# Self-attention scores in row tiles of 32 partitions, with the causal mask of the exponentials done by a GpSimd select

**Profile.** One profiled execution on the slowest core, in us unless ns is written; L12 is line 12 of the kernel. 1 busy time (PEld: TensorE's weight loads), 2 busy tenths in 40 slices (PEclk: granted clock), 3 DMA queues, 4 the chain that ended last, 5 costly groups with the idle time before them and its releaser, 6 DMA issues. The chain is left out here.

```text
span 1686.4 us, 23150 instructions
## 1 busy us (share of the span) xinstructions
PE 1427.9 (85%) x8983; PEld 893.6 (53%) x8983; DVE 946.2 (56%) x2227; ACT 671.4 (40%) x1285; POOL 148.8 (9%) x146
## 2 busy tenths in 40 slices
PE   5789777799699778988799688988394999998898
PEld 4456444556356444644456444645243566665676
DVE  4667464754766746766566746665545344444333
ACT  2465322322555336544455436543242333333211
POOL 0033000000041002400041002300000000000000
PEclk9899887999899879999999989999696999998999
DMA  3000001000000000000000000000002000000000
GB/s 125 39 9 2 1 1 75 22 36 1 4 17 1 1 18 19 2 1 18 8 13 1 2 17 19 2 1 18 11 42 102 1 1 1 1 1 1 1 1 13
DMA packets 5428, 27.23 MB, mean 16 GB/s; under 512 B 656, under 2 KB 3024, under 8 KB 4560
## 3 DMA queue, kind: packets, MB, share of 16 engines
q1 hardware_dynamic: 5328, 25.79, 4.2%
HBM read 25.26 MB, written 0.52 MB: 15 GB/s over the span
## 5 line engine op out<-in xcount | busy, mean ns | idle before, releaser
L599 DVE TENSOR_REDUCE minus_max<-ps 128x2 f32<-128x256 f32 (+1 forms) x320 | 249.2, 820 | 102.3 <-PE ps L591 102.2
L881 ACT ACTIVATE scratch<-ps 128x512 f32<-128x512 f32 (+1 forms) x480 | 220.2, 540 | 176.7 <-PE ps L804 176.5
L863 POOL TENSOR_TENSOR k_head<-stacks,consts 128x512 f16<-128x512 f16 x140 | 144.8, 1039 | 942.4 <-POOLq L80 465.8
L589 PE MATMUL ps<-k_head,stacks 128*128 128x128 f16 (+3 forms) x640 | 164.6, 311 | 15.5 <-POOL k_head L863 11.2
L802 PE MATMUL ps<-stacks,k_head 128*128 128x512 f16 (+3 forms) x640 | 162.2, 308 | 4.7 <-DVE stacks L912 3.9
L1023 PEld LDWEIGHTS ps<-weights,hidden 128*128 128x128 f32 x1216 | 143.6, 192 | 26.4 <-issue 23.4
L1023 PE MATMUL ps<-weights,hidden 128*128 128x128 f32 x1216 | 144.2, 275 | 1.9 <-DVE hidden L1076 1.9
L591 PE MATMUL ps<-masks 128*128 128x128 bf16 x640 | 131.3, 225 | 0.0
L804 PE MATMUL ps<-masks 128*128 128x128 bf16 x640 | 124.4, 223 | 0.0
L1076 DVE TENSOR_TENSOR hidden<-hidden,ps 128x512 f32<-128x512 f32 x88 | 60.3, 687 | 109.6 <-ACT hidden L1056 109.6
L262 PE MATMUL ps<-consts,xn 128*128 128x128 f32 x152 | 39.6, 429 | 91.8 <-DVE xn L204 49.3
(11 more groups left out here) (277 smaller groups left out, 2369.1 us busy)
## 6 DMA issues: line engine op xcount, KB each, us to landing
weights<-in_l3f SPq DMA_DIRECT2D x1, 4184.0 KB, 12.4
weights<-in_l2a SPq DMA_DIRECT2D x5, 707.5 KB, 4.6
weights<-in_l1f SPq DMA_DIRECT2D x1, 3076.0 KB, 10.3
weights<-in_l2b SPq DMA_DIRECT2D x4, 768.5 KB, 4.2
weights<-in_l0f SPq DMA_DIRECT2D x1, 2756.0 KB, 9.3
weights<-in_l3x SPq DMA_DIRECT2D x1, 2126.0 KB, 7.8
weights<-in_l0x SPq DMA_DIRECT2D x1, 2114.0 KB, 9.8
weights<-in_l2f SPq DMA_DIRECT2D x1, 1616.5 KB, 6.9
```

Of the source, the lines that this page charges most:

```text
L589: nc.tensor.matmul(out[:, 0:(i + 1) * P], core.q_stack[:, c, b * S + i * P:b * S + (i + 1) * P], core.k_head[:, (u % 2) * HPC + 2 * pair + ...
L599: return core.nc.vector.tensor_reduce(core.minus_max[:, u % 2, i, first:first + HROWS + 1:HROWS], banks[:, :, 0:(i + 1) * P], AX.X, ALU.ma ...
L863: nc.gpsimd.tensor_tensor(core.k_head[:, (u % 2) * HPC + j, :], core.k_stack[:, c, b * S:(b + 1) * S], core.consts["stack_rows"][:, j:j + ...
L881: nc.scalar.activation(core.head_probs[:, (u % 2) * HPC + j, at:at + w], ps[:, bank, 0:w], ACT.Exp, scale=float(HD) ** -0.5).then_inc(exp_ ...
```

**Timings so far.**

| | before |
|---|---|
| time, median of 3 (lowest, highest) | 1692.38 us (1690.32, 1695.45) |
| span of the profiled execution | 1686.4 us |
| PE, PEld busy | 1427.9 us (85%), 893.6 us (53%) |
| DVE, ACT, POOL busy | 946.2 us (56%), 671.4 us (40%), 148.8 us (9%) |

**Reference program.**

```python
def self_attention(x, wq, wk, wv, wo):          # x: (2, 512, 128), H = 16, hd = 8
    q = (x @ wq).reshape(b, s, H, hd)
    k = (x @ wk).reshape(b, s, H, hd)
    v = (x @ wv).reshape(b, s, H, hd)
    scores = jnp.einsum('bqhd,bkhd->bhqk', q, k) / np.sqrt(hd)
    scores = jnp.where(jnp.tril(jnp.ones((s, s), bool)), scores, -1e30)
    attn = jax.nn.softmax(scores, axis=-1)
    return jnp.einsum('bhqk,bkhd->bqhd', attn, v).reshape(b, s, d) @ wo
```

**Modification.** In the scores both ways, a matmul now contracts only the 32 rows of its head, placed in that head's row tile of the array by `tile_position`; the masked key copies and `stack_rows` are gone. The mask of the row scores is built from four matmuls of 32 rows for each head in place of one of 128 rows; the transposed scores get no mask, and after the exponentials GpSimd sets the part above the diagonal to zero, four heads at a time for one key tile. The transposed scores go by piece first and head second, through three banks in turn; the maxima's transposes use one of these banks. The first group of the row scores of unit u+1 is computed in unit u, the groups come in another order of head pairs and query tiles, and all values come after the maxima's transposes, in key tile order 0, 1, 3, 2. The diff, cut to its core (declarations, loads and an index of the masks are left out):

```diff
@@ -578,23 +578,38 @@
 TILE_ORDER = (0, 3, 2, 1)
+GROUP_PAIRS = (0, 1, 0, 1, 1, 0, 1, 0)
+GROUP_TILES = tuple(TILE_ORDER[GROUP_PAIRS[:g].count(GROUP_PAIRS[g])] for g in range(GROUPS))
+def head_rows(j):
+    return slice(HROWS * j, HROWS * (j + 1))
...
     nc = core.nc
-    b, c, pair, i = u // NC, u % NC, g // NTB, TILE_ORDER[g % NTB]
+    b, c, pair, i = u // NC, u % NC, GROUP_PAIRS[g], GROUP_TILES[g]
     for k in range(2):
-        out = banks[:, k, :]
-        nc.tensor.matmul(out[:, 0:(i + 1) * P], core.q_stack[:, c, b * S + i * P:b * S + (i + 1) * P],
-                         core.k_head[:, (u % 2) * HPC + 2 * pair + k, 0:(i + 1) * P], start=True, stop=False)
-        last = nc.tensor.matmul(out[:, i * P:(i + 1) * P], core.masks[:, 0, :], core.masks[:, 1, :], start=False, stop=True)
+        j = 2 * pair + k
+        nc.tensor.matmul(banks[:, k, 0:(i + 1) * P], core.q_stack[head_rows(j), c, b * S + i * P:b * S + (i + 1) * P],
+                         core.k_stack[head_rows(j), c, b * S:b * S + (i + 1) * P], start=True, stop=False,
+                         tile_position=(HROWS * j, 0))
+    for r in range(P // HROWS):
+        for k in range(2):
+            j = 2 * pair + k
+            last = nc.tensor.matmul(banks[:, k, i * P + HROWS * r:(i + 1) * P], core.row_masks[head_rows(j), 0, r, :],
+                                    core.row_masks[head_rows(j), 1, r, HROWS * r:P], start=False,
+                                    stop=(r == P // HROWS - 1), tile_position=(HROWS * j, 0))
     return last
...
-    pair, i = g // NTB, TILE_ORDER[g % NTB]
+    pair, i = GROUP_PAIRS[g], GROUP_TILES[g]
     first = ONE_ROW + 2 * pair * HROWS
@@ -613,7 +628,7 @@
     with core.stage() as (block, (product, parts_ready, whole_ready, high_ready, low_ready, stacked, out_by_scalar,
-                                  out_by_vector, v_ready, v_out, keys_masked, rows_ready, max_ready, *_)):
+                                  out_by_vector, v_ready, v_out, rows_ready, max_ready, *_)):
         def row_banks(g):
@@ -658,16 +673,16 @@
                                      stop=True).then_inc(stacked, 1)
-                    if t >= 2:
-                        g = (t - 2) * NC + c
-                        if g == 0:
-                            pe.wait_ge(keys_masked, HPC)
-                            emptied(pe, 0)
-                        elif g == 1:
-                            pe.wait_ge(low_ready, 4)
-                        else:
-                            pe.wait_ge(max_ready, g - 1)
-                        row_scores(core, 0, g, row_banks(g)).then_inc(rows_ready, 1)
+                    if t >= 2 and c % 2 == 1:
+                        for g in ((t - 2) * NC + c - 1, (t - 2) * NC + c):
+                            if g == 0:
+                                emptied(pe, 0)
+                                emptied(pe, first_key_stack)
+                            elif g == 1:
+                                pe.wait_ge(low_ready, 4)
+                            else:
+                                pe.wait_ge(max_ready, g - 1)
+                            row_scores(core, 0, g, row_banks(g)).then_inc(rows_ready, 1)
@@ -732,10 +747,6 @@
                     evacuate(dve, n)
-            emptied(dve, first_key_stack)
-            for j in range(HPC):
-                nc.vector.tensor_scalar(core.k_head[:, j, :], core.k_stack[:, 0, 0:S], core.consts["stack_rows"][:, j:j + 1],
-                                        None, ALU.mult).then_inc(keys_masked, 1)
             low(3)
@@ -753,13 +764,16 @@
     nc, ps = core.nc, core.ps
-    ident, ident_b = core.consts["ident"], core.masks[:, 0, :]
-    mask_cols = core.masks[:, 2, :]
-    PLACE = {0: (4, 0, 0), 1: (5, 0, S), 3: (5, S - P, 2 * S - P), 2: (6, 0, 2 * S)}
-    PIECES = ((4, (0,), 0, S), (5, (1, 3), S, S), (6, (2,), 2 * S, S // 2))
-    with core.stage() as (block, (keys_masked, rows_ready, max_ready, max_turned, max_added, scores_ready, exp_ready,
+    ident = core.consts["ident"]
+    PLACE = {0: (0, 0), 1: (0, S), 3: (S - P, 2 * S - P), 2: (0, 2 * S)}
+    PIECES = (((0,), 0, S), ((1, 3), S, S), ((2,), 2 * S, S // 2))
+    TILES = len(PIECES) * HPC
+    FIRST_BANK, N_BANKS = 4, 3
+    GROUP_AFTER = {1: 1, 2: 2, 4: 3, 5: 4, 7: 5, 8: 6, 10: 7, 11: GROUPS}
+    KEY_TILES = (0, 1, 3, 2)
+    with core.stage() as (block, (rows_ready, max_ready, max_turned, max_added, scores_ready, exp_ready, masked,
                                   attended_raw, raw_out, raw_turned, rsum_ready, attended_ready, landed,
@@ -769,57 +783,58 @@
+        def group(u, g):
+            return (u - 1) * GROUPS + g
+        def row_banks(n):
+            return ps[:, 2 * (n % 2):2 * (n % 2) + 2, :]
...
             def maxima(u, g):
-                n = (u - 1) * GROUPS + g
-                if g == 0:
-                    pe.wait_ge(keys_masked, HPC * u)
-                    pe.wait_ge(max_added, u)
+                n = group(u, g)
                 if n >= 2:
                     pe.wait_ge(max_ready, n - 1)
-                row_scores(core, u, g, ps[:, 2 * (n % 2):2 * (n % 2) + 2, :]).then_inc(rows_ready, 1)
+                row_scores(core, u, g, row_banks(n)).then_inc(rows_ready, 1)
...
                     pe.wait_ge(max_ready, GROUPS * u)
+                    pe.wait_ge(exp_ready, TILES * u - N_BANKS + 1)
                 for i in range(NTB):
-                    last = nc.tensor.transpose(ps[:, 0, i * P:(i + 1) * P], core.minus_max[:, u % 2, i, :], ident)
+                    last = nc.tensor.transpose(ps[:, FIRST_BANK, i * P:(i + 1) * P], core.minus_max[:, u % 2, i, :], ident)
                 last.then_inc(max_turned, 1)
-            def scores(u, j, pieces):
+            def scores(u, k):
+                b, c, j = u // NC, u % NC, k % HPC
+                n = u * TILES + k
+                if k == 0:
+                    pe.wait_ge(max_added, u + 1)
+                if n >= N_BANKS:
+                    pe.wait_ge(exp_ready, n - N_BANKS + 1)
+                for kt in PIECES[k // HPC][0]:
+                    col, _ = PLACE[kt]
+                    w = S - kt * P
+                    last = nc.tensor.matmul(ps[:, FIRST_BANK + n % N_BANKS, col:col + w],
+                                            core.k_stack[head_rows(j), c, b * S + kt * P:b * S + (kt + 1) * P],
+                                            core.q_stack[head_rows(j), c, b * S + kt * P:(b + 1) * S], start=True, stop=True,
+                                            tile_position=(HROWS * j, 0))
+                last.then_inc(scores_ready, 1)
+            def values(u):
                 b, c = u // NC, u % NC
-                if j == 0 and 0 in pieces:
-                    pe.wait_ge(max_added, u + 1)
-                for piece in pieces:
-                    bank, tiles, _, _ = PIECES[piece]
-                    n = (u * HPC + j) * len(PIECES) + piece
-                    if n >= len(PIECES):
-                        pe.wait_ge(exp_ready, n - len(PIECES) + 1)
-                    for kt in tiles:
-                        _, col, _ = PLACE[kt]
-                        w = S - kt * P
-                        nc.tensor.matmul(ps[:, bank, col:col + w], core.k_head[:, (u % 2) * HPC + j, kt * P:(kt + 1) * P],
-                                         core.q_stack[:, c, b * S + kt * P:(b + 1) * S], start=True, stop=False)
-                        last = nc.tensor.matmul(ps[:, bank, col:col + P], ident_b, mask_cols, start=False, stop=True)
-                    last.then_inc(scores_ready, 1)
-            def values(u, key_tiles):
-                b, c = u // NC, u % NC
-                if 0 in key_tiles:
-                    pe.wait_ge(exp_ready, (u + 1) * HPC * len(PIECES))
-                    if u >= 1:
-                        pe.wait_ge(attended_ready, u)
-                for kt in key_tiles:
-                    _, _, at = PLACE[kt]
+                if u >= 1:
+                    pe.wait_ge(attended_ready, u)
+                for n, kt in enumerate(KEY_TILES):
+                    pe.wait_ge(masked, NTB * u + n + 1)
+                    _, at = PLACE[kt]
                     w = S - kt * P
                     for j in range(HPC):
-                        rows = slice(HROWS * j, HROWS * (j + 1))
-                        last = nc.tensor.matmul(ps[rows, 7, kt * P:S], core.v_ones[:, b * NTB + kt, HPC * c + j, :],
+                        last = nc.tensor.matmul(ps[head_rows(j), 7, kt * P:S], core.v_ones[:, b * NTB + kt, HPC * c + j, :],
                                                 core.head_probs[:, (u % 2) * HPC + j, at:at + w],
-                                                start=(kt == 0), stop=(kt == NTB - 1), tile_position=(0, HROWS * j))
-                if NTB - 1 in key_tiles:
-                    last.then_inc(attended_raw, 1)
+                                                start=(n == 0), stop=(n == NTB - 1), tile_position=(0, HROWS * j))
+                last.then_inc(attended_raw, 1)
@@ -827,43 +842,41 @@
```

(109 more changed lines are left out.)

**Forecast.** The prediction took a ring through VectorE's maxima and TensorE's turn, values and next scores to bound self-attention, not one full engine. Its terms, 5 - 11.2 - 5.6 - 2.5 = -14 us, gave 1678 us, range 1655 to 1718.

**Outcome.** Slower: a run takes 4.1% more time than it did.

| | before | after |
|---|---|---|
| time, median of 4 executions (lowest, highest) | 1693.54 us (1690.32, 1695.45) | 1763.42 us (1759.83, 1764.45) |
| ratio, 95% interval | | 1.0411 (1.0392, 1.0429): slower |
| span of the profiled execution | 1686.4 us | 1762.6 us |
| mean granted TensorE clock, as a share of 2.4 GHz | 0.919 | 0.848 |

The account below looks back on a forecast made before the run.

Parts of the forecast that it names:

- the ring: Self-attention's repeating unit of 10.02 us: key tile 0's values in, first maxima and matmuls out; +0.15 us a unit, +5 us.
- Fewer mask columns elsewhere only lengthen TensorE's wait for VectorE: Self-attention units: mask work saved elsewhere on TensorE only adds waiting for VectorE; no time of its own in the sum.
- The first units: Masked key copies made by GpSimd go, and with them TensorE's waits for them, 11.2 us in all.
- The projections: VectorE's four masked key copies, 1.13 us in each of five projections, go: -5.6 us.
- The ends of the attentions: Last unit of each attention loses masks and does most values early: estimated 0.5 us each, -2.5 us.
- GpSimd's selects: Four a unit fit inside the ring if priced like a 1.04 us multiply; above about 1.6 us each they delay values.
- The strongest way to slower: Row tiles do not overlap, short row-mask matmuls each pay a weight load: 52 us over 35 units, 1731 us; slower 0.28.

**Why the prediction was wrong.**

**The main cause.** TensorE's granted clock fell in the units of self-attention, from 1.00 to 0.70 to 0.75 over the 30 middle units (the second to the seventh of the eight units in each of the five attentions), and a unit went from 10.02 to 12.48 us. The prediction had put +0.15 us a unit for the ring, that is, for the chain that repeats in each unit: VectorE's row maxima, their turn on TensorE, the values, and the next scores. It had treated the time that the change frees on TensorE as harmless ("Fewer mask columns elsewhere only lengthen TensorE's wait for VectorE"). That is the step that failed: every duration on the ring was taken at the full clock, which TensorE had in the kernel before, where it hardly waited (9.90 of 10.02 us busy in a unit). In the changed kernel its matmuls stand still for about 2 us of a unit, in waits for VectorE and ScalarE of at most 0.8 us each, and for a part of every unit the clock is 1.2 GHz. There the 32 value matmuls of a unit, which the change only moved, take 4.50 us; at full clock the same 32 took 2.36 us. Two runs show that the clock is the loss. With the transposed score matmuls issued twice the kernel became faster, 1745.0 us against 1763.4, and there the same instructions took 10.41 us a unit at full clock and 12.51 us at an average of 0.79. With the row tiles and their short masks alone undone the clock was 1.00 again and the time 1713.3 us, 50 of the 70 us. So the row tiles with their short masks cost the clock; which property of TensorE's work decides is not shown. The idle time alone does not: with the scores issued twice TensorE was idle for 1.9 us of a unit at a clock of 1.00, and with key tile 0's values put back ahead of the turn for 1.9 us of a unit at 0.78. The Trainium skill, "TensorE: Matmul & The Clock Gate", section "HAM oscillation — how this bites in real kernels", tells of a kernel whose clock falls again and again where bursts of matmuls alternate with waits. The trace agrees in the pattern (0.63 to 0.79 on average, unit by unit), though here the waits are short and for VectorE and ScalarE, not for a DMA.

**The ring at full clock, +0.15 us a unit.** Right in kind, too small: with the transposed score matmuls issued twice, a unit at full clock takes 10.41 us, 0.39 us more than before. The prediction put it down to key tile 0's values, which moved behind the turn. The runs bear this out in part. In the changed kernel with these values put back ahead of the turn, one middle unit ran wholly at full clock and took 10.01 us, as before the change. With the row tiles undone as well, the same edit took the last middle unit of each attention from 10.49 to 9.88 us, but left the others at 10.4 to 10.5 us (10.5 to 10.7 without it), because there the next unit's first row scores, now ahead of the values, wait for a bank and a key copy.

**The first units, -11.2 us for TensorE's waits for the masked copies that GpSimd made.** Right in sign, and mis-sized: the five first units, from the first to the second addition of the turned maxima, went from 69.6 to 45.4 us, 24.2 us less, even at a clock of 0.50 in the first attention (0.75 before). A part of that is only moved, since the first row-score group now comes ahead of the first addition, into the time that is counted with the projections.

**The projections, -5.6 us for VectorE's four copies.** Not seen. All that lies outside the units and the ends of the attentions grew by 12.5 us; 6.6 of these lie ahead of the first projection's row scores and behind the last attention, where the cause is open. In the first projection VectorE begins its first maximum 3.5 us after it begins its last key stack (85.84 to 89.38 us), against 2.4 before (83.24 to 85.68), although the copies are gone: the row scores are now issued in twos, after the second stack of a pair. The clock was lower there as well, 0.90 from the last key stack to the first addition, against 1.00. First units and this rest together, which does not depend on where the moved group is counted, gave back 11.7 us, where the prediction had 16.8.

**The ends of the attentions, -2.5 us.** Wrong in sign: 13.8 us more, 66.8 to 80.6. The clock there was 0.80 to 0.94, against 1.00 before, and with the row tiles undone, at 1.00 again, the ends take 68.5 us, so most of it is the clock.

**GpSimd's selects, which were to fit inside the ring.** Right: 0.63 us each, and in a middle unit the last one ends at 132.62 us, 0.7 us before the values begin.

**The strongest way to slower** (1731 us) had the right sign for the wrong reason, so the sign is luck. The prediction feared that row tiles do not overlap and that the short masks each pay a weight load. They do overlap. One row score of 512 columns in the kernel before, then two of them and their eight masks in the changed kernel, all at full clock:

```profile
120.41 0.38 PE L589 MATMUL ps<-k_head,stacks 128*128 128x512 f16 x1
...
139.53 0.39 PE L598 MATMUL ps<-stacks 32*128 32x512 f16 x2
...
139.76 0.30 PE L604 MATMUL ps<-row_masks 32*128 32x128 bf16 x8
```

The pair takes 0.39 us, what one such matmul showed before (0.38), and the eight masks 0.30. The Trainium skill, "TensorEngine Tiling (Array Packing)", section "Key Properties", says that different tiles can load weights and multiply in parallel, and the trace agrees. It was with this success that TensorE's clock fell; with the row tiles and their masks undone it was at 1.00 in all middle units.

**What to carry to other kernels.**

Before work is taken from a TensorE that is busy all the time but stands in a ring with other engines, ask what fills the time that it frees; if the ring does not become shorter, the clock may fall, as it did here, and then all that is left on TensorE gets slower, also matmuls that nobody touched. Look at the idle time, but do not take it for the clock: here units with the same idle time ran at 1.00 and at 0.78. So a forecast needs the ring at both levels of the clock: here 10.4 us a unit at the full clock and 13.2 us where it averaged 0.63, against 10.0 before. The granted clock by unit, and the same matmuls at both levels (32 value matmuls, 2.36 us at full clock and 4.50 us at 1.2 GHz), show the loss.

**What was unexpected of the hardware.**

- The clock fell although TensorE's matmuls never waited longer than 0.8 us in a middle unit. With the score matmuls issued twice it held 1.00 in three units running and averaged 0.79 in the next, with the same instructions.
- Adding useless matmuls made the kernel faster: 1763.4 to 1745.0 us with row-tile matmuls, to 1732.5 us with matmuls over all rows.
- A GpSimd select over 128 x 512 float32 took 0.63 us, less than the 1.04 us of its multiply of two float16 operands of that shape.
